# Constant products at both ends of a 16-head cross attention

### Which function is being tuned?

```python
def _L2_xattn_ref(x, y, Wq, bq, Wkv, bkv, Wo, bo):
    N_HEADS = 16
    b, l, d = x.shape
    m = y.shape[1]
    h = N_HEADS
    dh = d // h
    q = (jnp.einsum('bld,ed->ble', x, Wq) + bq).reshape(b, l, h, dh)
    kv = (jnp.einsum('bmc,ec->bme', y, Wkv) + bkv).reshape(b, m, h, 2 * dh)
    k, v = (kv[..., :dh], kv[..., dh:])
    scale = 1.0 / jnp.sqrt(jnp.asarray(dh, x.dtype))
    att = jax.nn.softmax(jnp.einsum('blhd,bmhd->blmh', q, k) * scale, axis=2)
    out = jnp.einsum('blmh,bmhd->blhd', att, v).reshape(b, l, d)
    return jnp.einsum('bld,ed->ble', out, Wo) + bo
```

### What does the change do?

A helper, `keep_clock`, multiplies the identity matrix with the first 500 columns of the keys and writes the product to a PSUM bank that nothing reads before it is written again. Behind each of the first seven waves of the first sequence stand two such products (in bank 3), and one behind its values. In the body of the last sequence they stand where in other sequences the next one's `tops` (one product each) and `values` (two products) stand, in bank 0. These are 15 and 10 products. The code of the other sequences is the same as before.

```diff
+                def keep_clock(bank, par, times):
+                    for _ in range(times):
+                        pe.matmul(k.bank(bank, 0, K3), k.ident[:, :], kt[:, par, 0:K3], start=True, stop=True)
+
                 def body(i, par, b):
                     other = 1 - par
                     rows(b, par)
                     if more(b):
                         tops(b + 1, other, 0)
+                    else:
+                        keep_clock(MAX_BANK, par, 1)
                     scores(b, par, 0)
                     if more(b):
                         tops(b + 1, other, 1)
+                    else:
+                        keep_clock(MAX_BANK, par, 1)
                     if since(b, 1):
                         total(b - 1, other)
                     scores(b, par, 1)
                     if more(b):
                         values(b + 1, other)
+                    else:
+                        keep_clock(MAX_BANK, par, 2)
                     sums(b, par, 0)
                     scores(b, par, 2)
                     if more(b):
                         tops(b + 1, other, 2)
+                    else:
+                        keep_clock(MAX_BANK, par, 1)
                     sums(b, par, 1)
                     scores(b, par, 3, (0,))
                     if more(b):
                         tops(b + 1, other, 3)
+                    else:
+                        keep_clock(MAX_BANK, par, 1)
                     scores(b, par, 3, (1,))
                     sums(b, par, 2)
...
                 for w in range(WAVES):
                     if w == V_WAVE:
                         values(0, 0)
+                        keep_clock(S_BANK, 0, 1)
                     tops(0, 0, w)
+                    keep_clock(S_BANK, 0, 2 if w < WAVES - 1 else 0)
```

### Where does the old version spend its time?

The page is one execution under the profiler, slowest core; times in us unless marked ns, Lnnn a source line. Parts: engine busy times, 40 slices in busy tenths (PEclk is TensorE's granted clock), DMA queues, the critical chain, the costliest instruction groups (busy, mean ns, idle before and its releaser), DMA issues. The chain is left out here.

```text
span 4516.9 us, 80079 instructions
## 1 busy us (share of the span) xinstructions
PE 3809.9 (84%) x29403; PEld 2392.3 (53%) x29403; DVE 2384.6 (53%) x5038; ACT 1859.9 (41%) x2848; POOL 1362.4 (30%) x860
## 2 busy tenths in 40 slices
PE   6998982379879997996996999999999777786898
PEld 2676761135457775443553565555555444453565
DVE  3778766622455554127992555555553554455443
ACT  4665640134443443444312344444343444554333
POOL 0554540000110000004660767666676211121100
PEclk7999985689989999998996999999998888997999
DMA  1222210001012331110000000000000000000354
GB/s 52 67 68 58 70 42 0 0 31 64 16 39 83 86 89 41 74 39 0 1 1 23 17 20 15 20 15 20 15 20 1 8 7 7 7 0 5 80 150 110
DMA packets 51589, 165.23 MB, mean 37 GB/s; under 512 B 18842, under 2 KB 20701, under 8 KB 51341
## 3 DMA queue, kind: packets, MB, share of 16 engines
q1 hardware_dynamic: 51469, 163.69, 12.6%
HBM read 162.41 MB, written 1.22 MB: 36 GB/s over the span
## 5 line engine op out<-in xcount | busy, mean ns | idle before, releaser
L1257 DVE TENSOR_REDUCE max_parts<-ps 112x3 f32<-112x1500 f32 x256 | 440.6, 1721 | 516.3 <-PE ps L1107 516.3
L1051 POOL TENSOR_TENSOR added_probs<-added_probs,probs_t 125x1792 f32<-125x1792 f32 x128 | 509.7, 3982 | 56.7 <-ACT probs_t L1234 47.2
L1234 ACT ACTIVATE probs_t<-ps 125x1792 f32<-125x1792 f32 x192 | 319.7, 1665 | 475.9 <-PE ps L1133 475.9
L1107 PE MATMUL ps<-keys_t,q_masked 32*112 32x500 f32 x1536 | 286.4, 632 | 54.3 <-DVE max_parts L1257 41.5
L1130 PE MATMUL ps<-q_masked,keys_t 32*125 32x224 f32 x3072 | 302.0, 375 | 3.0 <-ACT neg_max_rows L1227 0.5
L397 POOL MEMSET vin<- 128x64 f32 x6 | 0.9, 153 | 972.3 <-SPq L365 972.3
L2174 POOL TENSOR_SCALAR scores<-scores,top 112x1500 f32<-112x1500 f32 x32 | 178.1, 5566 | 308.3 <-DVEq L2399 308.3
L1507 ACT ACTIVATE hidden<-ps,expert_w 128x448 f32<-128x448 f32 x272 | 172.4, 635 | 239.5 <-PE ps L1478 216.8
L806 PE MATMUL ps<-ctx_t,q_ctx 97*112 97x500 f32 (+1 forms) x576 | 266.5, 600 | 4.7 <-ACT q_ctx L889 2.8
L1133 PE MATMUL ps<-neg_max_rows,ones 1*125 1x224 f32 x3072 | 265.4, 356 | 0.0
L1914 POOL TENSOR_TENSOR faded<-state,work 128x256 f32<-128x256 f32 x112 | 125.5, 1121 | 446.6 <-issue 353.1
(11 more groups left out here) (420 smaller groups left out, 7774.3 us busy)
## 6 DMA issues: line engine op xcount, KB each, us to landing
ctx_t<-in_ctx_t SPq DMA_DIRECT2D x96, 562.5 KB, 4.7
ctx_r<-in_ctx_r SPq DMA_DIRECT2D x96, 509.2 KB
ctx_cols<-in_ctx_t SPq DMA_DIRECT2D x32, 562.5 KB, 4.2
gate_rows<-gates_l SPq DMA_DIRECT2D x16, 896.0 KB, 5.3
ctx_r<-in_ctx_r SPq DMA_DIRECT2D x96, 59.1 KB
expert_w<-in_L0f_e SPq DMA_DIRECT2D x9, 514.5 KB, 3.4
expert_w<-in_L1f_e SPq DMA_DIRECT2D x8, 514.5 KB, 3.6
enc_ff<-in_L2f_ff SPq DMA_DIRECT2D x4, 514.5 KB, 3.3
```

The lines of the kernel that those rows point to most:

```text
L1051: pool.tensor_tensor(added[:, :, :, :], before, pt[:, u % 3], ALU.add).then_inc(units_added, 1)
L1107: mm = pe.matmul(k.bank(MAX_BANK + i % 3, 0, K3, p1=R), qm[group(g), par, at:at + R], kt[group(g), par, c * K3:(c + 1) * K3], start=True, ...
L1234: act.activation(pt[:, u % 3], score_banks(), ACT.Exp).then_inc(exp_done, 1)
L1257: dve.tensor_reduce(parts[:, par, 3 * w:3 * w + 3], k.ps[0:R, MAX_BANK:MAX_BANK + 3, 0:K3], AX.X, ALU.max).then_inc(tops_read, 1)
```

### How fast was the old version?

| | |
|---|---|
| median of 3 runs | 4521.15 us (4514.38 to 4531.15) |
| the profiled execution | 4518.71 us, span 4516.9 us |
| mean granted TensorE clock | 0.914 |
| busy, share of the span | TensorE 84%, VectorE 53%, ScalarE 41%, GpSimd 30% |

### What did the forecast say?

TensorE's half clock was taken to bound both ends of the stage. About 7.5 us from the first sequence and 5 from the last sum to 12.5 us off 4521: 4509 us predicted, range 4499 to 4521.

### Faster or slower?

Change in run time: -0.29%.

| | before | after |
|---|---|---|
| median of 20 runs | 4527.93 us (4514.38 to 4545.03) | 4513.73 us (4504.51 to 4523.06) |
| ratio, 95% interval | | 0.9971 [0.9961, 0.9981], 8.6 to 17.7 us less |
| span of the profiled execution | 4516.9 us | 4513.8 us |

The account below looks back on a forecast made before the run.

Parts of the forecast that it names:

- The first sequence: First sequence's waves, values and next keys: products in the waits raise TensorE's clock within two waves, about 7.5 us gained.
- the slow start: First sequence's first waves: products at half clock overrun the waits before the clock rises, costing back some 3 us.
- The last sequence: Last sequence at full clock: five additions wait 1.17 us less, products inside split units give 1 back, about 5 us gained.
- GpSimd as the limit: Last sequence: at full clock GpSimd's additions, 3.97 us each, become the limit near 4.0 us.
- The way to slower: Both ends: clock stays at half, waves and last sequence's products lose 25 us together, 4546 us; chance of slower 0.03.

### Why was the prediction right in its sum and wrong about the cause in the last sequence?

The prediction was 12.5 us less: 7.5 from the first sequence, whose waits the products fill until TensorE's clock rises, and 5 from the last one, kept at full clock by its own products. Measured were 14.2 us (interval 8.6 to 17.7), and 12.0 us in the traces of the stage with its projection. **The main cause is TensorE's clock, which the products behind the first sequence's waves raise early: it goes from 0.50 to 1.00 when 6.2 us have passed since the start of the first wave, and not 40.6. That shortens the first sequence by 9.3 us and, by moving the rise, also lets the last sequence keep its clock. With those products alone the whole kernel took 4505.43 us against 4523.05, ratio 0.9952 [0.9931, 0.9973], which the interval does not separate from the 0.9971 of the full change.** That the sum came out so near is partly luck: a first term too small, a last term that the products of the last sequence did not have to earn, and a longer projection that was left out offset each other.

**The first sequence: right, and larger.** It was said that the clock rises within the first two waves, that a wave then costs 2.93 us instead of 3.85, and that values and next keys halve. It rose in the second wave; waves came 2.94 us apart; values took 2.89 us for 5.48, keys 2.78 for 5.11. The term that was mis-sized is the slow start: 3 us of cost predicted, 1.1 measured (first wave to values, 8.78 us against 7.70), because only the first pair of products, 3.70 us, ran wholly at half clock. Hence 9.3 us and not 7.5.

**The last sequence: the amount about right, the cause wrong.** It was taken for granted that the clock of 0.50 there belongs to the code, and that only products in it can change that. TensorE pauses 1.15 us before the last sequence's `rows` and 0.47 us behind them, and in the kernel before the clock fell right behind these pauses. With products only in the first sequence, and the code and the pauses of before in the last one, that sequence took 34.41 us instead of 39.85, at clock 1.00 until its units were done. Repetitions of the layer, six in one launch, bear it out: where the part from the first sequence's `rows` to the last one's took its usual 987.6 us, four of four layers in the form before lost the clock in the last sequence (39.7 to 40.1 us), and four of four with the first sequence's products alone kept it (34.4 us).

So the same pauses cost the clock or not, depending on when they fall after the clock last rose. All five samples of before (the whole kernel and the four layers) reached the last `rows` 987.8 to 988.0 us behind the rise and lost the clock; the five with the first sequence's products alone reached them 1012.8 to 1013.4 us behind it and kept it. Layers whose middle took longer, and where the clock rose anew in it, went both ways: two in the form before, without any product, kept the clock (34.4 us), and one with the first sequence's products lost it (40.3 us). The products of the first sequence thus keep the clock in the last one only by moving the moment. What sets one moment apart from another was not measured.

The Trainium skill (TensorE: Matmul & The Clock Gate, "What's actually happening") says that the watch on the engine's activity runs freely and is not reset when a kernel starts. The traces agree in so far as the same work with the same pauses was at 0.50 in one and at 1.00 in another.

**What the ten products in the last sequence do.** Alone they do what was predicted: with them only, the last sequence took 35.48 us instead of 39.85, and the clock held in the whole kernel and in four repeated layers although `rows` began 987.7 to 988.0 us behind the rise, where without products it was lost in five of five. Of the times of the whole kernel the interval does not separate this gain from none (ratio 0.9985 [0.9968, 1.0003]). But the two parts do not add up. Where the first sequence's products stand already, the ten add work: 35.72 us against 34.41, and the projection behind took 7.55 against 6.47 us. In repeated layers with the usual middle the whole, up to the layer norm behind the projection, took 1061.2 us with all products, 1059.7 with the first sequence's alone, 1070.2 with the last one's alone and 1073.7 with none.

**GpSimd as the limit: wrong for the kernel as changed.** The prediction let its additions of 3.97 us set the pace. In fact TensorE did, busy 10.00 of 10 us in the middle of the last sequence: exponentials came 4.50 us apart behind the two products and 4.90 us apart where a product splits a unit, against 3.65 elsewhere, and the additions waited up to 0.87 us. Without the products in the split units and one of the two, the additions ran back to back, as they did with no product in the last sequence (16.12 us for four); that took 34.99 us, 0.7 less than the full change.

**Left out of the prediction:** the projection. TensorE waits 3.07 us for the last addition and 3.63 us more, and the projection then ran at half clock, 1.46 us longer than before.

**The way to slower** (the clock stays at half, because narrow products already fill the last sequence at 0.50, and 23 products cost 25 us) did not happen in any trace of the changed kernel; in the first sequence the clock rose while products of 128 rows stood between the narrow ones.

### What carries over to other kernels?

Where a profile shows a granted clock of 0.50 in a stretch whose engine waits for another, constant products in those waits can raise it and pay for themselves, even if they overrun a few waits. But a low clock behind a short pause may belong to the moment and not to the code: before paying for products there, repeat the stretch several times in one launch and see whether it is always low. And price each part of such a change alone, because here the second part, which by itself shortened the last sequence by 4.4 us, made the layer 1.5 us longer beside the first (1061.2 against 1059.7 us).

### What did the runs show of the hardware?

- Narrow work kept TensorE 97% busy by the records (19.49 of 20 us) and the clock still stayed at 0.50 for some 30 us of the last sequence; with products on all 128 rows in the waits of the first one it rose within 6.2 us of the first wave's start.
- The same pauses of 1.15 and 0.47 us cost the clock where they came 987.8 to 988.0 us behind its last rise (five of five) and not where they came 1012.8 to 1013.4 us behind it (five of five).
- With products in the last sequence the clock held at the moment at which it was lost without them (987.7 to 988.0 us behind the rise, five of five).
- In seven of 24 repeated layers TensorE paused about 3 us at some turns of its loop, and the middle then took 57 to 185 us longer. These layers loaded instructions through the loop (69 to 132 packets in the middle, against about 15 in the others). The six whole kernels showed no longer middle; why only some layers do it is open.
